# A graph network kernel on one core: the first layer in two merged stages, and other orders of work in the leave and logits stages

## Chip, core and metric
One core of a Trainium2 chip runs the program. The metric is the device time of one execution in microseconds (us); lower is better. A timed figure is the median of several runs.

## What is computed
100000 nodes with 128 features, 25000 edges sorted by their target `dst`. Four blocks, each on the layer-normalised, clipped x, are added to x one after another. The change touches the first layer of the first block:

```python
h = relu(layernorm(x))                       # 100000 x 128
for l in range(3):
    msg = relu(h[src] + edge_attr @ We[l] + be[l])
    z = h + segment_sum(msg, dst)
    z = relu(z @ W1[l] + b1[l]) @ W2[l] + b2[l]
    h = relu(batch_norm(z)) + 0.1 * h
x = x + h
```

The second block averages over source nodes three times, the third is an attention over edges with four heads (its logits, and their greatest value, are made in the stage `logits`), the fourth a weighted sum over edges.

## The kernel before
Only nodes at an edge get anything from a neighbour. So the kernel has a dense part, all nodes in 49 groups of 2048 (98 half blocks of 1024), features on the partitions in DRAM tensors `hd` and `zd`, and an edge part, 25 groups (GE) of 1024 edges, each with the target and the source rows of its edges (`xe`, `he`, `ze`). `agg` holds the sums per target. Engines have an instruction list each and wait for semaphores; within a list the order is as written. `stage()` ends in a barrier of all engines. Nothing is planned by costs: the order is that of the loops.

The first layer has four stages. `first(True)` (tiles fd_) goes over the 49 groups: loads of x on ScalarE's queue, layer norm on VectorE (`ln_sums`, L542 on, `ln_root` on ScalarE, L556, `ln_apply`, L566), transposes on TensorE (L731), relu on ScalarE (L717), first product (L741), relu (L756), second product (L750), statistics and copy of the product on VectorE (`z_out`, L768, L769, L772), stores of h and z on SP. Beside this GpSimd gathers the rows of x of all edges (L632, 16 gathers of 128 rows per edge group), looks up in a table where the source nodes stand (L647, 8 per group) and stores the rows to `xe` (L638). `first(False)` (fe_) normalises and turns those rows. `messages(0)` (m_) makes the messages and scans them per target (L1057). `layer(0, False)` (l0e_) gathers the sums of the sources (L781) and does both products for the edge rows.

Layers 1 and 2 have two stages each: `into` (i_), the target side of 25 edge groups with 36 dense half blocks spread over the 25 turns (class `Nodes`: `when` gives each turn its steps, early and late), and `sources` (o_), the source side with the other 62 half blocks. `into` of layer 1 also loads h of the sources into `h_src`, a tile that stays in SBUF to the end of layer 2, and has GpSimd look up the targets (L1268).

`leave` (v_) ends the block for the edge rows and does 16 half blocks of `Rest`, the dense end of the blocks. On each engine its turn is written as one list. TensorE: `turn_h(g-1)` (L1911), transposes of group g (L1924), `rest.pe_a` (mix transposes L1750, additions L1757 to L1763), `rest.pe_b`. ScalarE: `h_out(g-1)` (L1854), `rest.act_a`, root, units (L1847), `rest.act_b`, scaled rows xn (L1872). VectorE: L1885, `rest.dve_a`, additions x1 (L1893), sums, `rest.dve_b`, reciprocal. TensorE's transposes share two PSUM banks with `turn_h`.

`logits` (q_) has 28 turns: 16 gathers per group on GpSimd into two sets of `got_rows` (L2126), and on VectorE, in this order, the leaky relu `lr` of group g-2 (L2242) with the peak, additions (L2254), statistics (L2263), `rest.dve_a` (L1698 on), scale and the sources' rows (L2284), `qk` of g-1 (L2291), `rest.dve_b`. ScalarE's rows are L2222, its last copy of a turn (L2230) is what lr reads.

## Time and profile before
| | us |
|---|---|
| median of 3 runs | 7324.38 |
| their range | 7319.14 to 7325.55 |
| the profiled execution's own time | 7339.33 |
| its span | 7337.5 |
| busy: TensorE, VectorE, ScalarE, GpSimd | 4772.2, 4563.3, 3441.9, 2933.4 |
| first layer, four stages | 334.2 to 2033.8 |

The profile shows one execution. Durations in it are of that execution; the span goes from its first to its last instruction. PE is TensorE's products, PEld its weight loads, DVE VectorE, ACT ScalarE, POOL GpSimd, SP the engine that here issues transfers. Overlapping instructions of a group count once in its busy time, so a mean times a count can be more. PEclk is the clock granted to TensorE, as a share of the full one. A row of a windows view gives a stretch and its length, the busy time (and instructions) of PE, PEld, DVE, ACT and POOL, then PEclk, the mean busy share of the 16 DMA engines, and the GB/s they moved.

### The profile page before, as it was taken

The numbers are of one execution on the slowest core, as the hardware profiler recorded it, in microseconds if no ns is written. First come the engines' busy times: TensorE is split into PE (matmuls) and PEld (weight loads), VectorE is DVE, ScalarE is ACT, GpSimd is POOL, SyncE is SP. The second block draws the span as 40 slices with busy tenths as digits, with TensorE's granted clock in tenths as the row PEclk, the third lists the DMA queues.
The fourth block names the chain that finished last, engine by engine and source line by source line (L and its number), as shares of the span: only waits on it lengthen the run. The fifth ranks groups of instructions, "written<-read, shape, count | busy, mean of one in ns | idle before, by whom it ended". The sixth has DMA issues, their size and how long they took to land. (4 is left out here: it accounts for less than half of the span.)

```text
span 7337.5 us, 77544 instructions
## 1 busy us (share of the span) xinstructions
PE 4772.2 (65%) x18893; PEld 2899.3 (40%) x19075; DVE 4563.3 (62%) x12808; ACT 3441.9 (47%) x6467; POOL 2933.4 (40%) x2860
## 2 busy tenths in 40 slices
PE   4377772366766677767677565586675766565776
PEld 4333331223322233323233254465563444355664
DVE  3399995744456533366533366697886656577887
ACT  0133331221156655566655467575664555454332
POOL 6677772005565043200233100006676655100776
PEclk9988885558989888889988777798897888766998
DMA  4277774546689888889899887676796655554664
GB/s 61 57 276 266 275 265 145 184 164 206 224 301 351 327 277 296 280 322 340 309 317 317 307 314 281 243 259 235 236 319 220 234 213 204 205 181 154 197 207 148
DMA packets 614431, 1782.59 MB, mean 243 GB/s; under 512 B 172572, under 2 KB 176433, under 8 KB 604388
## 3 DMA queue, kind: packets, MB, share of 16 engines
q1 hardware_dynamic: 485072, 1492.69, 57.6%
q0 software_dynamic: 96800, 168.13, 7.9%
q10 hardware_dynamic: 32116, 116.80, 5.2%
q8 instruction: 163, 2.67, 0.1%
q14 instruction: 280, 2.29, 0.1%
HBM read 1009.59 MB, written 770.40 MB: 243 GB/s over the span
## 5 line engine op out<-in xcount | busy, mean ns | idle before, releaser
L1493 POOL DMA_INDIRECT o_sums<-agg,src_e x400 | 417.2, 1043 | 1377.7 <-POOLq L122 787.4
L2003 POOL DMA_INDIRECT a_sums<-agg,src_e x400 | 438.1, 1095 | 1015.3 <-POOLq L122 882.4
L1226 PE MATMUL psum<-o_d_hid,w 128*128 128x512 f32 x496 | 323.2, 787 | 267.0 <-ACT o_d_zo L1193 267.0
L781 POOL DMA_INDIRECT l0e_sums<-agg,src_e x200 | 199.1, 996 | 659.3 <-POOLq L122 520.8
L1207 DVE BATCH_NORM_STATS2 stat_all<-psum 128x6 f32<-128x512 f32 x392 | 261.1, 691 | 280.9 <-PE psum L1226 279.9
L781 POOL DMA_INDIRECT z_sums<-agg,src_e x200 | 215.5, 1077 | 493.5 <-POOLq L122 421.9
L1547 DVE TENSOR_TENSOR o_xs<-h_src,psum 128x512 f32<-128x512 f32 x100 | 64.6, 684 | 435.8 <-PE psum L1560 435.8
L1226 PE MATMUL psum<-i_d_hid,w 128*128 128x512 f32 x288 | 179.2, 755 | 199.8 <-ACT i_d_zo L1193 199.8
L2126 POOL DMA_INDIRECT q_got_rows<-x2d,dst_e x200 | 204.3, 1021 | 238.1 <-ACT q_xn L2222 154.8
L1226 PEld LDWEIGHTS psum<-o_d_hid,w 128*128 128x128 f32 x496 | 103.3, 230 | 448.5 <-issue 444.0
L1197 ACT ACTIVATE o_d_hid<-psum,cols 128x512 f32<-128x512 f32 x248 | 170.4, 687 | 213.6 <-PE psum L1226 205.4
L731 PE MATMUL psum<-ident,fd_xn 128*128 128x128 f32 x784 | 161.4, 342 | 167.4 <-DVE fd_xn L566 163.6
L741 PE MATMUL psum<-fd_h,w 128*128 128x512 f32 x392 | 249.5, 776 | 17.5 <-ACT fd_h L717 6.9
L1268 POOL DMA_INDIRECT dst_e<-table,gdst_i x200 | 218.3, 1092 | 100.5 <-issue 67.4
L731 PE MATMUL psum<-ident,fe_xn 128*128 128x128 f32 x400 | 104.8, 427 | 232.4 <-DVE fe_xn L566 228.7
L1220 PE MATMUL psum<-o_d_hin,w 128*128 128x512 f32 x496 | 248.8, 624 | 1.3
L404 POOL DMA_INDIRECT table<-num_i,put_i x200 | 205.6, 1028 | 84.3 <-issue 84.3
L2039 DVE TENSOR_TENSOR_SCAN a_run<-a_kept,a_run,a_h 128x512 f32<-128x512 bf16 x147 | 188.8, 1284 | 75.1 <-ACT a_h L2013 46.2
L632 POOL DMA_INDIRECT fd_rows<-in_x,gdst_i x200 | 201.0, 1005 | 86.0 <-issue 83.6
L2505 POOL DMA_INDIRECT out<-z_res,put_i x200 | 199.7, 998 | 78.6 <-issue 56.7
L1402 DVE TENSOR_TENSOR i_msg<-h_src,psum 128x512 f32<-128x512 f32 x100 | 68.1, 687 | 261.8 <-issue 168.0
L1187 ACT ACTIVATE o_d_zin<-o_d_zin,norm_c,norm_a 128x512 f32<-128x512 f32 x248 | 187.5, 804 | 89.1 <-DMA o_d_zin<-zd 88.8
(444 smaller groups left out, 15393.6 us busy)
## 6 DMA issues: line engine op xcount, KB each, us to landing
o_d_zin<-zd SPq DMA_DIRECT2D x124, 512.0 KB, 6.6
o_d_hin<-hd SPq DMA_DIRECT2D x124, 512.0 KB, 4.5
hd<-o_d_hin SPq DMA_DIRECT2D x124, 512.0 KB, 7.3
zd<-o_d_zo SPq DMA_DIRECT2D x124, 512.0 KB
hd<-fd_h SPq DMA_DIRECT2D x98, 512.0 KB
zd<-fd_z SPq DMA_DIRECT2D x98, 512.0 KB
fd_xin<-in_x ACTq DMA_DIRECT2D x97, 512.0 KB
agg<-a_rows SPq DMA_DIRECT2D x75, 512.0 KB, 3.1
```

Of the source, the lines that this page charges most:

```text
L404: pool.indirect_dma_start(table[:, :], bass.IndirectOffsetOnAxis(ap=put_i[:, t:t + 1], axis=0), num_i[:, t:t + 1], None, bounds_check=N - ...
L632: pool.indirect_dma_start(rows[:, 8 * k + t, :], None, x[:, :], bass.IndirectOffsetOnAxis(ap=of[:, g * 8 + t:g * 8 + t + 1], axis=0), boun ...
L731: t = pe.transpose(bank[0][:, c, j * P:(j + 1) * P], xn[:, 4 * c + j, :], ident[:, :])
L741: m = pe.matmul(bank[1][:, c, :], w1[:, l, :], h[:, c, :], start=True, stop=c not in masked)
L781: pool.indirect_dma_start(sums[:, t, :], None, of[:, :], bass.IndirectOffsetOnAxis(ap=src_e[:, c:c + 1], axis=0), bounds_check=LAST_ZR, oo ...
L1207: dve.bn_stats(stat_all[:, 2 * (self.first + m) + c, :], self.p2[:, c, :]).then_inc(self.counted, 1)
L1220: pe.matmul(self.p1[:, c, :], w1[:, l, :], self.hin[:, j % 3, c, :], start=True, stop=True).then_inc(self.mm1, 1)
L1226: pe.matmul(self.p2[:, c, :], w2[:, l, :], self.hid[:, c, :], start=True, stop=True).then_inc(self.mm2, 1)
L1268: pool.indirect_dma_start(dst_e[:, t:t + 1], None, table[:, :], bass.IndirectOffsetOnAxis(ap=gdst_i[:, t:t + 1], axis=0), bounds_check=N - ...
L1493: pool.indirect_dma_start(sums[:, g % 2, t, :], None, agg[0][:, :], bass.IndirectOffsetOnAxis(ap=src_e[:, c:c + 1], axis=0), bounds_check= ...
L2003: pool.indirect_dma_start(sums[:, g % 2, t, :], None, of[:, :], bass.IndirectOffsetOnAxis(ap=src_e[:, c:c + 1], axis=0), bounds_check=LAST ...
L2126: pool.indirect_dma_start(got_rows[:, g % 2, 8 * k + t, :], None, of[:, :], bass.IndirectOffsetOnAxis(ap=ids[:, c:c + 1], axis=0), bounds_ ...
```

## The change
The four stages of the first layer become two. `begin(0, 14)` (i_ again) has the target side: in each of 25 turns the gathers of x's rows (GpSimd), their stores to `xe` (SP), the norms of targets and sources, the messages, the scan, and both products of the targets; with it 28 half blocks of the dense first pass (class `FirstNodes`). ScalarE now scales the targets' rows (`apply_t`), VectorE the sources'. `sources(0, h_src, 14, 35)` has the look-ups, the gathers of the sums, the products of the sources, and 70 dense half blocks; it also loads `h_src`, so `into(1)` no longer does. The copy of the product is ScalarE's, and statistics go to `stat_all` at once. In `leave`, `turn_h` and `h_out` come later in the turn; in `logits`, `lr` and the peak go behind `qk`. Removed as a whole: `first`, `products`, `hidden`, `z_out`, `layer`, `messages` (above). The core of the rest:

```diff
--- before.py
+++ after.py
+    class FirstNodes:
...
+        def when(self, i, turns, late):
+            steps = self.n + 4
+            mine = range(i * steps // turns, (i + 1) * steps // turns)
+            half = (len(mine) + 1) // 2
+            return mine[half:] if late else mine[:half]
...
+        def act_step(self, act, j):
+            m = j - 4
+            for c in range(2 if self.has(m) else 0):
+                act.wait_ge(self.counted, 2 * m + c + 1)
+                reuse(act, self.stored_z[m % 2], 16 * (m // 2))
+                act.activation(self.zo[:, m % 2, c, :], self.prod[:, c, :], ACT.Copy).then_inc(self.z_ready, 1)
+            m = j - 2
+            for c in range(2 if self.has(m) else 0):
+                act.wait_ge(self.turned, 2 * m + c + 1)
+                reuse(act, self.stored_h[m % 3], 16 * (m // 3))
+                reuse(act, self.mm1, 2 * (m - 3) + c + 1)
+                act.activation(self.h[:, m % 3, c, :], self.turn_to[:, c, :], ACT.Relu).then_inc(self.h_ready, 1)
+            m = j - 3
+            for c in range(2 if self.has(m) else 0):
+                act.wait_ge(self.mm1, 2 * m + c + 1)
+                reuse(act, self.mm2, 2 * (m - 1) + c + 1)
+                act.activation(self.hid[:, c, :], self.prod[:, c, :], ACT.Relu, bias=b1[:, 0:1]).then_inc(self.hid_ready, 1)
+            if self.has(j):
+                act.wait_ge(self.var, j + 1)
+                ln_root(act, self.mv[:, j % 2, :, :], 8, self.sd)
...
+        def dve_step(self, dve, j):
+            m = j - 4
+            for c in range(2 if self.has(m) else 0):
+                dve.wait_ge(self.mm2, 2 * m + c + 1)
...
+                dve.bn_stats(stat_all[:, 2 * (self.first + m) + c, :], self.prod[:, c, :]).then_inc(self.counted, 1)
+            if self.has(j):
+                dve.wait_ge(self.loaded[j % 4], 16 * (j // 4) + 16)
+                reuse(dve, self.normed, 2 * (j - 2) + 2)
+                ln_sums(dve, self.steps, self.xin[:, j % 4, :, :], self.st, self.mv[:, j % 2, :, :], 8, self.var)
+            m = j - 1
+            if self.has(m):
+                at = self.first + m
+                dve.wait_ge(self.sd, m + 1)
+                reuse(dve, self.turned, 2 * (m - 2) + 2)
+                ln_apply(dve, self.steps, self.xn[:, m % 2, :, :], self.xin[:, m % 4, :, :], self.mv[:, m % 2, :, :], 8,
+                         self.normed, free_=free[:, 8 * at:8 * at + 8])
+
+        def pe_step(self, pe, j):
+            m = j - 2
+            for c in range(2 if self.has(m) else 0):
+                pe.wait_ge(self.normed, 2 * m + c + 1)
+                reuse(pe, self.h_ready, 2 * (m - 1) + c + 1)
+                for i in range(4):
+                    t = pe.transpose(self.turn_to[:, c, i * P:(i + 1) * P], self.xn[:, m % 2, 4 * c + i, :], ident[:, :])
+                t.then_inc(self.turned, 1)
+            m = j - 3
+            for c in range(2 if self.has(m) else 0):
+                pe.wait_ge(self.h_ready, 2 * m + c + 1)
+                reuse(pe, self.counted, 2 * (m - 1) + c + 1)
+                reuse(pe, self.z_ready, 2 * (m - 1) + c + 1)
+                pe.matmul(self.prod[:, c, :], w1[:, 0, :], self.h[:, m % 3, c, :], start=True, stop=True).then_inc(self.mm1, 1)
+            for c in range(2 if self.has(m) else 0):
+                pe.wait_ge(self.hid_ready, 2 * m + c + 1)
+                pe.matmul(self.prod[:, c, :], w2[:, 0, :], self.hid[:, c, :], start=True, stop=True).then_inc(self.mm2, 1)
...
+    def begin(first_group, n_groups):
...
+                for g in range(GE):
+                    s = g % 2
+                    for k, of in enumerate((gdst_i, src_i)):
+                        reuse(pool, normed_s if k else normed_t, 2 * (g - 2) + 2)
+                        reuse(pool, stored_x[s][k], 16 * (g // 2))
+                        for t in range(8):
+                            c = g * 8 + t
+                            pool.indirect_dma_start(got_rows[:, s, 8 * k + t, :], None, x[:, :],
...
+                def store_x(g):
+                    for k in range(2):
+                        sp.wait_ge(got[g % 2][k], 128 * (g // 2) + 128)
+                        sp.dma_start(edge_rows(xe, g * GRP + k * HALF), flat8(got_rows[:, g % 2, 8 * k:8 * k + 8, :]))\
+                          .then_inc(stored_x[g % 2][k], 16)
...
+                for g in range(GE):
+                    for j in nodes.when(g, GE, False):
+                        nodes.sp_step(sp, j)
+                    if g:
+                        store_r(g - 1)
+                    if g < GE - 1:
+                        load_a(g + 1)
+                        store_x(g + 1)
+                    store_h(g)
+                    if g:
+                        store_z(g - 1)
+                    for j in nodes.when(g, GE, True):
+                        nodes.sp_step(sp, j)
...
+                for g in range(GE):
+                    s = g % 2
+                    for c in range(2):
+                        act.wait_ge(turned_s, 2 * g + c + 1)
+                        reuse(act, stored_hs[s], 16 * (g // 2))
+                        act.activation(hs[:, s, c, :], bank[0][:, c, :], ACT.Relu).then_inc(hs_ready, 1)
+                    if g:
+                        z_out(g - 1)
+                    for c in range(2):
+                        act.wait_ge(turned_t, 2 * g + c + 1)
+                        reuse(act, stored_ht[s], 16 * (g // 2))
+                        act.activation(ht[:, s, c, :], bank[0][:, 2 + c, :], ACT.Copy).then_inc(ht_ready, 1)
+                    for j in nodes.when(g, GE, False):
+                        nodes.act_step(act, j)
+                    for c in range(2):
+                        act.wait_ge(pre_ready, 2 * g + c + 1)
+                        act.activation(msg[:, c, :], msg[:, c, :], ACT.Relu, bias=be[:, 0:1]).then_inc(msg_ready, 1)
+                    root(g + 1)
+                    for c in range(2):
+                        act.wait_ge(turned, 2 * g + c + 1)
+                        reuse(act, stored_r, 16 * g)
+                        act.activation(rows[:, c, :], bank[0][:, c, :], ACT.Copy).then_inc(row_ready, 1)
+                    apply_t(g + 1)
+                    for c in range(2):
+                        act.wait_ge(mm1, 2 * g + c + 1)
+                        reuse(act, stored_z, 16 * g)
+                        act.activation(hid[:, c, :], bank[0][:, 2 + c, :], ACT.Relu, bias=b1[:, 0:1]).then_inc(hid_ready, 1)
+                    for j in nodes.when(g, GE, True):
+                        nodes.act_step(act, j)
...
+                for g in range(GE):
+                    s = g % 2
+                    if g:
+                        z_count(g - 1)
+                    for j in nodes.when(g, GE, False):
+                        nodes.dve_step(dve, j)
+                    for c in range(2):
+                        dve.wait_ge(hs_ready, 2 * g + c + 1)
+                        dve.wait_ge(mm_w, 2 * g + c + 1)
+                        reuse(dve, mm1, 2 * (g - 1) + c + 1)
+                        dve.tensor_tensor(msg[:, c, :], hs[:, s, c, :], bank[0][:, c, :], ALU.add).then_inc(pre_ready, 1)
+                    sums_of(g + 1)
+                    dve.wait_ge(loaded_k, 16 * g + 16)
+                    for c in range(2):
+                        dve.wait_ge(msg_ready, 2 * g + c + 1)
+                        reuse(dve, turned, 2 * (g - 1) + c + 1)
+                        reuse(dve, x_ready, 2 * (g - 1) + c + 1)
+                        reuse(dve, scanned, 2 * g + c)
+                        prior = run[:, 0, CH - 1:CH] if c else run[:, 1, CH - 1:CH] if g else begun[:, :]
+                        dve.tensor_tensor_scan(run[:, c, :], kept[:, c, :], msg[:, c, :], prior,
+                                               ALU.mult, ALU.add).then_inc(scanned, 1)
+                    for c in range(2):
+                        dve.wait_ge(ht_ready, 2 * g + c + 1)
+                        dve.wait_ge(scanned, 2 * g + c + 1)
+                        dve.tensor_tensor(msg[:, c, :], ht[:, s, c, :], run[:, c, :], ALU.add).then_inc(x_ready, 1)
+                    apply_s(g + 1)
+                    for j in nodes.when(g, GE, True):
+                        nodes.dve_step(dve, j)
+                z_count(GE - 1)
...
+                for g in range(GE):
+                    if g:
+                        second(g - 1)
+                    turn_x(g, 1)
+                    pe.wait_ge(loaded_a, 16 * g + 16)
+                    turn_x(g, 0)
+                    for c in range(2):
+                        pe.wait_ge(hs_ready, 2 * g + c + 1)
...
+                    for c in range(2):
+                        pe.wait_ge(scanned, 2 * g + c + 1)
+                        for i in range(4):
+                            t = pe.transpose(bank[0][:, c, i * P:(i + 1) * P], run[:, c, i * P:(i + 1) * P], ident[:, :])
+                        t.then_inc(turned, 1)
+                    pe.wait_ge(loaded_m, 16 * g + 16)
+                    for c in range(2):
+                        pe.wait_ge(x_ready, 2 * g + c + 1)
+                        pe.matmul(bank[0][:, 2 + c, :], w1[:, 0, :], msg[:, c, :], start=True, stop=False)
+                        pe.matmul(bank[0][:, 2 + c, :], big0[:, :], mask[:, c, :], start=False, stop=True).then_inc(mm1, 1)
+                    for j in nodes.when(g, GE, True):
+                        nodes.pe_step(pe, j)
+                second(GE - 1)
...
-                    if l == 1:
-                        sp.dma_start(wide(h_src, g), he[:, bass.ds(g * GRP + HALF, HALF)]).then_inc(loaded_s, 16)
...
+                def look(g):
+                    for t in range(8 * g, 8 * g + 8 if not l and g < GE else 8 * g):
+                        pool.indirect_dma_start(src_e[:, t:t + 1], None, table[:, :],
+                                                bass.IndirectOffsetOnAxis(ap=src_i[:, t:t + 1], axis=0),
+                                                bounds_check=N - 1, oob_is_err=False).then_inc(looked[g % 2], 16)
+
+                look(0)
                 for g in range(GE):
+                    look(g + 1)
+                    if not l:
+                        pool.wait_ge(looked[g % 2], 128 * (g // 2) + 128)
                     for k in range(2):
                         reuse(pool, turned, 2 * (g - 2) + k + 1)
...
+                def load_s(g):
+                    if not l and g < GE:
+                        reuse(sp, x_ready, 2 * (g - 4) + 2)
+                        sp.dma_start(wide(h_src, g), he[:, bass.ds(g * GRP + HALF, HALF)]).then_inc(loaded_s[g % 4], 16)
+
+                for g in range(3):
+                    load_s(g)
                 nodes.sp_begin(sp)
...
@@ -1855,12 +1821,12 @@

                 units(0)
                 for g in range(GE):
-                    if g:
-                        h_out(g - 1)
                     for j in rest.when(g, GE):
                         rest.act_a(act, j)
                     act.wait_ge(var_ready, g + 1)
                     ln_root(act, mv, 8, sd_ready)
+                    if g:
+                        h_out(g - 1)
                     if g < GE - 1:
                         units(g + 1)
                     for j in rest.when(g, GE):
@@ -1906,25 +1872,24 @@
                 def turn_h(g):
                     for c in range(2):
                         pe.wait_ge(normed, 2 * g + c + 1)
-                        pe.wait_ge(x1_ready, 4 * g + c + 1)
+                        pe.wait_ge(x1_ready, 4 * min(g + 1, GE - 1) + c + 1)
                         for i in range(4):
                             t = pe.transpose(bank[0][:, c, i * P:(i + 1) * P], xn[:, 4 * c + i, :], ident[:, :])
                         t.then_inc(turned_h, 1)

                 for g in range(GE):
-                    if g:
-                        turn_h(g - 1)
                     for c in range(U):
                         pe.wait_ge(h3_ready, 4 * g + c + 1)
                         if c < 2:
-                            reuse(pe, h_ready, 2 * (g - 1) + c + 1)
-                        else:
-                            reuse(pe, x1_ready, 4 * (g - 1) + c + 1)
+                            reuse(pe, h_ready, 2 * (g - 2) + c + 1)
+                        reuse(pe, x1_ready, 4 * (g - 1) + c + 1)
                         for i in range(4):
                             t = pe.transpose(bank[0][:, c, i * P:(i + 1) * P], hin[:, g % 2, c, i * P:(i + 1) * P], ident[:, :])
                         t.then_inc(turned, 1)
                     for j in rest.when(g, GE):
                         rest.pe_a(pe, j)
+                    if g:
+                        turn_h(g - 1)
                     for j in rest.when(g, GE):
                         rest.pe_b(pe, j)
                 turn_h(GE - 1)
...
                 for g in range(TURNS):
-                    m = g - 2
-                    for c in range(2 if has(m) else 0):
-                        dve.wait_ge(raw_ready, 2 * m + c + 1)
-                        dve.scalar_tensor_tensor(lr[:, m % 2, c, :], lr[:, m % 2, c, :], 0.2, lr[:, m % 2, c, :], ALU.mult,
...
                         dve.tensor_tensor(qk[:, c, :], qk[:, c, :], bank[0][:, 2 + c, :], ALU.mult).then_inc(qk_ready, 1)
+                    m = g - 2
+                    for c in range(2 if has(m) else 0):
+                        dve.wait_ge(raw_ready, 2 * m + c + 1)
+                        dve.scalar_tensor_tensor(lr[:, m % 2, c, :], lr[:, m % 2, c, :], 0.2, lr[:, m % 2, c, :], ALU.mult,
+                                                 ALU.max).then_inc(lr_ready, 1)
+                    if has(m):
...
-    first(True)
-    first(False)
-    messages(0)
-    layer(0, False)
-    batch_norm(0)
-    INTO = 18
+    INTO = (14, 18, 18)
+    begin(0, INTO[0])
     with ExitStack() as held:
         h_src = held.enter_context(nc.sbuf_tensor("h_src", [P, GE, 2, CH], F32))
-        for l in range(1, LAYERS):
-            into(l, h_src, 0, INTO)
-            sources(l, h_src, INTO, GD - INTO)
+        for l in range(LAYERS):
+            if l:
+                into(l, h_src, 0, INTO[l])
+            sources(l, h_src, INTO[l], GD - INTO[l])
             batch_norm(l)
```

## Rows read from the trace of the kernel before
**Rows 1.** Windows: stretch, us, busy us by engine; clock, DMA share, GB/s
```profile
334.20:1099.40 765.20, 578.58 (x1568) 266.42 (x1568) 713.38 (x2794) 279.72 (x491) 590.46 (x609) 0.86 0.76 265
1099.40:1161.40 62.00, 0.00 (x0) 0.00 (x0) 0.00 (x0) 0.00 (x0) 39.60 (x42) 0.52 0.31 67
1161.40:1438.30 276.90, 104.75 (x400) 70.50 (x400) 231.02 (x1150) 66.94 (x150) 0.00 (x0) 0.58 0.53 190
1438.30:1670.50 232.20, 142.89 (x300) 61.36 (x300) 101.13 (x127) 65.93 (x100) 0.00 (x0) 0.58 0.47 156
1670.50:2033.80 363.30, 253.43 (x837) 125.82 (x850) 155.90 (x277) 60.82 (x100) 199.15 (x200) 0.94 0.66 217
2041.20:2566.70 525.50, 349.59 (x826) 146.87 (x838) 311.13 (x447) 332.39 (x516) 218.33 (x200) 0.88 0.93 338
3127.00:3616.60 489.60, 343.61 (x825) 143.60 (x838) 311.11 (x447) 329.96 (x516) 0.00 (x0) 0.90 0.92 336
3616.60:4169.80 553.20, 396.17 (x896) 166.89 (x896) 189.20 (x300) 306.67 (x472) 208.87 (x200) 0.87 0.90 307
4177.20:4701.00 523.80, 275.58 (x1576) 236.62 (x1592) 330.97 (x1096) 341.29 (x745) 0.00 (x0) 0.73 0.77 288
```

**Rows 2.** Groups by line, GpSimd, 340:1099 (busy us, mean ns | idle before)
```profile
L632 POOL DMA_INDIRECT fd_rows<-in_x,src_i x187 | 186.5, 997 | 57.0 <-issue 57.0
```

**Rows 3.** Groups by line, GpSimd, 1099.4:1161.4
```profile
L632 POOL DMA_INDIRECT fd_rows<-in_x,src_i x14 | 13.9, 995 | 4.3 <-issue 4.3
```

**Rows 4.** Groups by line, VectorE, 334.2:1161.4
```profile
L769 DVE COPY fd_z<-psum 128x512 f32<-128x512 f32 x196 | 131.4, 671 | 0.0
...
L772 DVE TENSOR_SCALAR stat_all<-fd_zst 128x24 f32<-128x24 f32 x49 | 12.6, 258 | 0.0
```

**Rows 5.** Groups by line, ScalarE, the same stretch
```profile
L756 ACT ACTIVATE fd_hid<-psum,cols 128x512 f32<-128x512 f32 x196 | 134.7, 687 | 135.6 <-PE psum L741 135.6
L717 ACT ACTIVATE fd_h<-psum 128x512 f32<-128x512 f32 x196 | 115.5, 597 | 199.3 <-PE psum L731 152.4 <-DMA hd<-fd_h 44.6 <-issue 2.0
```

**Rows 6.** Timeline of the logits stage (start us, us, engine, line, [idle before <-releaser])
```profile
5979.83 1.88 PE L2314 MATMUL psum<-q_h,wq 128*128 128x512 f32 x4
...
5981.43 2.14 DVE L2284 TENSOR_SCALAR q_xn<-q_x,q_mv 128x128 f32<-128x128 f32 x8
...
5985.68 3.17 ACT L2222 ACTIVATE q_xn<-q_got_rows,q_mv 128x128 f32<-128x128 f32 x8
...
5989.62 0.99 POOL L2126 DMA_INDIRECT q_got_rows<-x2d,dst_e  x1 [12.68 <-ACT q_xn L2222]
...
5990.64 1.04 PE L2308 MATMUL psum<-ident,q_xn 128*128 128x128 f32 x8
...
5995.52 1.32 DVE L2242 SCALAR_TENSOR_TENSOR q_lr<-q_lr 128x512 f32<-128x512 f32 x2 [9.19 <-ACT q_lr L2230]
...
5999.95 1.65 DVE L2263 BATCH_NORM_STATS2 q_st<-q_got_rows 128x6 f32<-128x128 f32 x8
...
6004.99 1.94 PE L1750 MATMUL psum<-ident,q_d_xn 128*128 128x128 f32 x8 [8.24 <-DVE q_d_x L1698]
...
6029.51 1.32 DVE L2242 SCALAR_TENSOR_TENSOR q_lr<-q_lr 128x512 f32<-128x512 f32 x2 [9.19 <-ACT q_lr L2230]
```

**Rows 7.** Groups by line, VectorE, 1438.3:1670.5
```profile
L1057 DVE TENSOR_TENSOR_SCAN m_run<-m_kept,m_run,m_msg 128x512 f32<-128x512 bf16 x25 | 32.1, 1284 | 3.3
```

**Rows 8.** The tile of the gathered rows in the dense stage
```profile
DMA to landing us min/median/max: 3.0/4.6/8.8
```

**Rows 9.** Waits of the leave stage, 4200:4680 (us, times, longest)
```profile
PE psum L1911 <- ACT v_xn L1872: 218.1, 46, 16.3
DVE v_x L1893 <- PE psum L1924: 105.8, 63, 10.5
```

**Rows 10.** Waits of the logits stage, 5600:6345
```profile
DVE q_lr L2242 <- ACT q_lr L2230: 188.9, 28, 10.3
```

**Rows 11.** The tile of the gathered rows in logits (ns min/median/max, first and last start)
```profile
L2126 POOL DMA_INDIRECT q_got_rows<-agg,src_e x200: 992/997/1307, 5610.7 to 6281.1; - x100
```

644 lines of the change are left out of this document (219 added, 425 removed).

## The prediction
> **What bounds the kernel now.** I read the stage table first, then the groups by line of the stages that the change rewrites, then waits and one turn of the logits stage in order of time. Stages run one after another. In the table [rows 1] the reader is to see how long each lasts and that hardly any fills an engine. The first layer is the stages from 334.2 to 2033.8: 1699.6 us. In its dense stage VectorE is busy 713.4 of 765.2 us, its bound. Then GpSimd works on alone for 62.0 us, the others having no instruction. The three edge stages behind, 276.9, 232.2 and 363.3 us, hold VectorE for 231.0, 101.1 and 155.9 us and ScalarE for under 67 each. So the first layer does its dense work and its edge work in turn, where the later layers' two stages do them side by side. GpSimd has a pace of its own: a gather every 1.30 us beside a busy VectorE ((186.5 + 57.0)/187) [rows 2], and every 1.30 with the others silent ((13.9 + 4.3)/14) [rows 3].
>
> **Prices.** The new code has neither VectorE's product copy (131.4 us) nor its copy of statistics (12.6), so a dense half block of 1024 nodes costs VectorE (713.4 - 131.4 - 12.6)/98 = 5.81 us [rows 1, 4]. It costs ScalarE two relus at 0.60, two at 0.69 and two product copies at 0.60 (by the relu's row), 3.8, some 4.1 with the root [rows 5]. It costs TensorE 8 transposes, 1.04, and four products, 1.88 for two: 4.8 us [rows 6].
>
> **begin: 25 turns, 28 half blocks in 32 steps.** An edge group costs VectorE 16 statistics 3.3 (1.65 for 8), 8 scalings 2.14 [rows 6], some eight small operations 1.5 (estimated), four additions at 0.66 (1.32 for two), two scans 2.56 [rows 7], two product statistics taken as additions, 1.3: 13.5 us. With 28/25 of 5.81 it is busy 20.0 per turn; GpSimd 16 x 1.30 = 20.8. I take neither as the bound but the order of the work. One turn, counted from the end of z_count(g-1): VectorE does its early step to 5.9, pre to 7.3, sums_of(g+1) to 11.7. Meanwhile TensorE turns x and weighs to 4.6 and does its step to 9.2; ScalarE's step ends at 8.5, the messages at 10. VectorE scans to 14.3, adds ht to 15.7, has reciprocal and scale at 16.1. Now apply_t(g+1), 3.17 us on ScalarE, stands ahead of hid(g): to 19.3, first hid 20.0, second product 21.0, z_count to 22.7. VectorE, done with apply_s at 18.2, waits 2.9 of it. In 7 turns a late step fills that wait, but ScalarE's and TensorE's late steps stand ahead of the second product: 27.9. The mean is 24.2; with 0.8 for hops between engines I take 25. Ahead of the turns lie 16 gathers 20.8 and 4.6 to landing [rows 8], around them norms and tail, 14: 39 in all. **25 x 25 + 39 = 665**; bounds are 560 (turns of 20.8) and 889 (34.0, from one lr to the next in the logits stage, which gathers and normalises alike [rows 6]).
>
> **sources(0): 25 turns, 70 half blocks.** By the prices above VectorE does 2.8 x (5.81 + 0.53, the dense stage's own gap per half, 51.8/98) + 1.4 for xs = 19.2; at the next xs it waits for TensorE's second edge product and transposes, 1.9 + 0.5: 21.6. GpSimd's 8 look-ups and 8 gathers take 20.8, TensorE 3.8 x 4.8 = 18.2, ScalarE 13.9. The first turn waits for 20 gathers and their landing, 30. **25 x 21.6 + 30 + 5 = 575**; bounds 550 (20.8) and 660 (25, a whole step of TensorE not covered). DMA is close behind. The second into stage moves 336 GB/s x 489.6 us = 164.5 MB at a share of 0.92: 2.74 us per MB at full share [rows 1]. Here 260 transfers of 0.52 MB take 373, and 400 gathers at 0.34 (the second sources stage has 498 us of share for 157 MB, 429, and 200 gathers) 137: 510, or 548 at a share of 0.93. In begin the same sum gives 500. In begin the stores of x's rows move from GpSimd to SP, and the dense loads from ScalarE's queue to SP: some 12 issues a turn at 0.4, 5 of 25 us. SP waits for the gathers of g+1 ahead of storing h of g; by the loop above they have landed some 7 us before the turn begins, so nothing queues behind. The first layer: 1699.6 - 665 - 575, **-460**.
>
> **into(1)** drops 25 loads of 0.52 MB, and VectorE's wait for them. It takes 525.5 us, the same stage without them 489.6 [rows 1]; that difference, 35.9, also has GpSimd's 200 look-ups, which stay. **-32** (0 to -36).
>
> **leave.** TensorE begins a turn with turn_h(g-1) and waits there for ScalarE's rows, 218.1 us in 46 waits; behind it VectorE waits 105.8 for the transposes [rows 9]. Afterwards turn_h stands behind pe_a, and h_out behind the root, and both waits lose their cause; turn_h has a new one, the turn's own first two additions of VectorE, made while TensorE is at pe_a. What is late next is ScalarE: units 2.9, Rest 10.6, rows 3.2, h_out and root 1.5 (by rows 5, 6), and some 3 of waiting for TensorE's additions, 21 a turn, with DMA at 20 (13 transfers, 6.8 MB). The share of 0.77 over 523.8 us is 403, 434 at 0.93 [rows 1]. **-60** (0 to -90).
>
> **logits.** VectorE begins a turn with lr(g-2) and waits for ScalarE's last copy, in all 188.9 us in 28 times [rows 10]. In the turn from 5995.5 to 6029.5 the chain is plain [rows 6]: VectorE had stood 9.19, so TensorE's mix transposes stand 8.24 for VectorE, and GpSimd had stood 12.68 for ScalarE. Behind qk the operand is a turn old; what waits for lr, the store and the peak, is not needed in the turn. The turns of 34.0 us become some 27.5, now a loop of ScalarE's last copy, TensorE's transposes and additions (10) and ScalarE's work behind (17). 15 such turns would give 95; the short ones without Rest lengthen, as gathers run less far ahead. **-80** (0 to -160: from 5610.7 to 6281.1 [rows 11] lie 392 gathers, at least 510 us). No work is added, so I set no loss.
>
> **Sum** against the profiled execution: 7339.3 - 460 - 32 - 60 - 80 = 6707. It ran 15 above the median of the runs, 7324.4, so **6693**.
>
> TensorE's granted clock is 0.58 in the two edge stages [rows 1]: there it ran largely at 1.2 GHz. With 14 to 18 us of work in turns of 22 to 25 I cost it at 2.4 GHz; at the other level its step in sources would be 9.6 us and the stage TensorE-bound, which the dense stage's 0.86 speaks against.
>
> **Rivals.** (a) The forecast, 6560 to 6800: 0.60.
> (b) *Serial turns*: begin's turns are 34.0 and sources' 25, since norms, message, scan and product pass from engine to engine: 889 + 660, 7002 in all. For: rows 6. Against: a third of that turn hung on lr, which begin hasn't. A begin of 29 a turn gives 6793. 0.10.
> (c) *The gathers' pace everywhere*: 560, 550, into -36, leave -90, logits -160: 6449, or half way, 6570. Against: but for the dense one no stage here comes near one engine's bound. 0.12.
> (d) *The reordered stages give nothing*, as the wait comes back at the next point of the order: 6833. 0.11.
> (e) *Slower gathers*: if each scaling of VectorE held GpSimd up for its 0.27 us, 17 a turn in begin and 22 in sources, GpSimd's turns would be 25.4 and 26.8: 675 and 705, 6833 in all. Against: rows 2 and 3, the same 1.30 us with VectorE and without. 0.04.
> (f) *Slower than before*: gathers and work alternate, as GpSimd refills a set of got_rows only once it is normalised and SP, which stands in order, has stored it. Turns are then 20.8 + 4.6 + 25 and 20.8 + 4.6 + 21.6, 97 together: 2500 for the first layer, 7950 in all. It decides once the two turns pass (1699.6 + 172 - 74)/25 = 72 together, against 46.6. Against: with the same two sets GpSimd in logits runs so far ahead that it stands 12.68 us. 0.03.
>
> The Trainium skill ("SBUF — State Buffer", Who interferes with whom) says that VectorE's scalings between SBUF tiles can hold a port pair that GpSimd needs to write descriptors, and that it then waits fully; this speaks against the change, and by it the sum is (e)'s. The trace doesn't show that cost: the dense stage has the same scalings and kept 1.30 us a gather.
>
> **How the numbers follow.** The time is (a)'s. The range, 6570 to 6850, leaves out the far ends of (b), (c) and (f). A measurement here tells 0.2%, 15 us, from no change. Faster 0.96, same 0.01, slower 0.03.
>
> **What would show it.** Right: begin 665 and sources(0) 575 long; in begin VectorE's longest wait at z_count; the v_xn and the lr waits gone; leave's DMA share over 0.85. Wrong: gathers spaced over 1.30; begin's turns near 34; as long a wait as before at leave's additions or at logits' reciprocal.

## The result, and the profile after

The changed kernel takes 6604.13 us (median of 4, 6593.16 to 6613.93), the kernel before 7324.97 in the same measurement: a ratio of 0.9015 [0.8998, 0.9031]. The forecast was 6693 us. The profiled execution took 6593.16 us, with a span of 6591.3.

Windows of the changed kernel: stretch, length, busy us of each engine, granted clock, DMA share, GB/s. In order: begin, sources(0), into(1), leave, logits, and four full turns of leave (turns with dense work in them). The first four rows stand against [rows 1].

```profile
332.60:960.10 627.50, 403.75 (x1375) 208.84 (x1398) 485.42 (x1731) 355.22 (x722) 412.65 (x401) 0.89 0.73 254
960.10:1546.60 586.50, 459.63 (x1520) 222.45 (x1520) 451.81 (x1872) 312.77 (x590) 398.63 (x400) 0.95 0.73 255
1554.00:2050.30 496.30, 346.31 (x825) 145.12 (x838) 311.10 (x447) 330.33 (x516) 217.84 (x200) 0.90 0.92 331
3643.70:4051.30 407.60, 257.67 (x1576) 212.86 (x1592) 323.64 (x1096) 334.97 (x745) 0.00 (x0) 0.81 0.93 373
4945.00:5611.60 666.60, 466.84 (x1998) 305.87 (x2016) 435.53 (x1559) 395.37 (x891) 417.21 (x401) 0.84 0.67 235
3767.00:3833.80 66.80, 53.77 (x340) 44.15 (x344) 62.71 (x216) 66.80 (x153) 0.00 (x0) 0.90 1.02 421
```

Measured from the start of one stage to the start of the next, the time went here:

| stage | before | after | change | predicted |
|---|---|---|---|---|
| first layer | 1699.6 | 1214.0 (begin 627.5, sources(0) 586.5) | -485.6 | -460 (665, 575) |
| into(1) | 525.5 | 496.3 | -29.2 | -32 |
| leave | 527.9 | 407.6 | -120.3 | -60 |
| logits | 755.1 | 666.6 | -88.5 | -80 |
| all else | | | -22.6 | 0 |
| span | 7337.5 | 6591.3 | -746.2 | -632 |

Of "all else", 11 us are into(2), whose code is unchanged. Its length in the profiles of all runs below is anywhere from 478 to 494 us with the same instructions, so this is no gain of the change.

The waits tell what holds each rewritten stage. Columns: the engine and tile that waits, what it waited for, us in all, times, longest. First begin, 340 to 950:

```profile
PE psum L1173 <- DVE i_run L1127: 116.5, 50, 13.7
...
DVE stat_all L1099 <- PE psum L1157: 77.5, 48, 9.3
```

VectorE's longest wait is at z_count, the product statistics (L1099), 77.5/25 = 3.1 us a turn, as forecast (2.9). But for the first and last few turns, the message additions (L1118) start every 22.2 or 22.3 us in turns without a late step and every 27.0 to 27.8 with one.

Sources(0), 970 to 1540:

```profile
ACT o_d_zo L844 <- DVE stat_all L870: 100.4, 47, 3.3
...
PE psum L896 <- ACT o_d_zo L844: 62.6, 69, 2.8
...
DVE o_xs L1513 <- issue: 59.9, 23, 4.9
```

But for the first and last few turns, the xs additions follow each other every 22.0 to 22.4 us, mostly 22.1; VectorE stands 59.9/23 = 2.6 us ahead of each ("issue" is where the trace shows no releaser; the experiment on TensorE's order shows which it was; in the steady turns it is mostly 2.4). Leave, 3660 to 4040, beside [rows 9]:

```profile
PE psum L1887 <- DVE v_hin L1851: 75.7, 24, 15.0
...
PE psum L1877 <- ACT v_xn L1838: 27.4, 11, 6.2
```

TensorE's wait for ScalarE's rows fell from 218.1 to 27.4 us, and VectorE's at the additions of x, 105.8 before, is gone from the list of all its waits there. What took their place is the last line of the windows: in four full turns ScalarE is busy 66.80 of 66.80 us. One turn of it, in order of time (start, us, line, operation, count):

```profile
3799.56 2.96 ACT L1813 ACTIVATE v_zin<-v_zin,norm_c,norm_a 128x512 f32<-128x512 f32 x4
3802.38 3.22 ACT L1645 ACTIVATE v_d_xn<-v_d_x,v_d_mv 128x128 f32<-128x128 f32 x8
3805.46 3.22 ACT L1652 ACTIVATE v_d_x<-v_d_x,v_d_mv 128x128 f32<-128x128 f32 x8
3808.54 3.22 ACT L1838 ACTIVATE v_xn<-v_x,v_mv 128x128 f32<-128x128 f32 x8
3811.62 1.55 ACT L1619 ACTIVATE v_d_zin<-v_d_zin,norm_c,norm_a 128x512 f32<-128x512 f32 x2
...
3815.33 1.11 ACT L1820 ACTIVATE v_h<-psum 128x512 f32<-128x512 f32 x2
3816.28 2.27 ACT L1813 ACTIVATE v_zin<-v_zin,norm_c,norm_a 128x512 f32<-128x512 f32 x3
```

No line has an idle bracket. The durations add up to 18.2 us, but the turn, from L1813 to L1813, is 16.72: each group starts some 0.15 us before the one ahead has ended. Logits, 4945 to 5611, beside [rows 10]:

```profile
DVE q_x L2208 <- DMA q_got_rows<-agg,src_e: 109.0, 12, 23.4
DVE q_mv L2232 <- ACT q_mv L2173: 92.0, 25, 6.2
...
POOL q_got_rows L2091 <- ACT q_xn L2187: 66.8, 15, 10.9
```

The wait at lr, 188.9 us before, is gone. The wait at the reciprocal (q_mv), which the prediction had named as a sign of being wrong if it stayed as long as before, has grown from 64.5 to 92.0:

```profile
DVE q_mv L2278 <- ACT q_mv L2208: 64.5, 25, 4.6
```

From one addition to q_x (L2208) to the next, the 15 turns with Rest in the steady part were 32.4 to 33.9 us and are now 22.7 to 26.1, mostly 24.8: 129 us less. The three turns without Rest, 15.6 each before, are 28.6, 28.3 and 24.6: 35 us more. The 109.0 us of VectorE's waits for gathered rows lie in the first seven groups (77 us) and at the ends of those three turns (12.3, 11.7 and 6.9); in the turns with Rest there is none over 0.8. What holds these is a loop of ScalarE and TensorE. One turn (start, us, engine, line; the bracket is idle time and what ended it):

```profile
5154.42 1.06 ACT L2195 ACTIVATE q_lr<-psum 128x512 f32<-128x512 f32 x2
5155.14 1.94 PE L2273 MATMUL psum<-ident,q_xn 128*128 128x128 f32 x8 [4.24 <-ACT q_lr L2195]
...
5163.92 0.60 ACT L1630 ACTIVATE q_d_x<-psum 128x512 f32<-128x512 f32 x1 [2.05 <-PE psum L1729]
...
5179.08 1.05 ACT L2195 ACTIVATE q_lr<-psum 128x512 f32<-128x512 f32 x2
```

TensorE's transposes wait for ScalarE's last copy (L2195), ScalarE's next copy of Rest waits for TensorE's additions (L1729), and ScalarE's work behind it ends with the last copy of the turn, 24.7 us after the one before.

### The profile page after: what moved, and what is told of

It is laid out like the page before. It is cut to its first block and busy times, and to the rows that moved or that the text cites. A ratio compares the mean times of both kernels' runs of the same rounds, so it can differ in the third digit from the quotient of the medians.

```text
span 6591.3 us, 76375 instructions
## 1 busy us (share of the span) xinstructions
PE 4498.5 (68%) x18682; PEld 2770.9 (42%) x18875; DVE 4287.8 (65%) x12063; ACT 3628.3 (55%) x6938; POOL 2922.2 (44%) x2810
## 5 line engine op out<-in xcount | busy, mean ns | idle before, releaser
L1447 POOL DMA_INDIRECT o_sums<-agg,src_e x600 | 618.9, 1032 | 1400.2 <-POOLq L122 746.4
L1513 DVE TENSOR_TENSOR o_xs<-h_src,psum 128x512 f32<-128x512 f32 x150 | 97.0, 684 | 549.0 <-PE psum L1526 489.1
L938 POOL DMA_INDIRECT i_got_rows<-in_x,gdst_i x200 | 201.0, 1005 | 117.7 <-issue 84.4
L1434 POOL DMA_INDIRECT src_e<-table,src_i x200 | 199.4, 997 | 118.8 <-issue 60.3
L938 POOL DMA_INDIRECT i_got_rows<-in_x,src_i x200 | 211.0, 1055 | 60.9 <-issue 57.3
L2091 POOL DMA_INDIRECT q_got_rows<-agg,src_e x200 | 208.7, 1043 | 60.9 <-issue 60.9
L2040 PE MATMUL psum<-ident,a_run 128*128 128x128 f32 x600 | 118.7, 331 | 169.9 <-DVE a_run L2004 169.8
```

The source lines that it names most:

```text
L938: pool.indirect_dma_start(got_rows[:, s, 8 * k + t, :], None, x[:, :], bass.IndirectOffsetOnAxis(ap=of[:, c:c + 1], axis=0), bounds_check= ...
L1434: pool.indirect_dma_start(src_e[:, t:t + 1], None, table[:, :], bass.IndirectOffsetOnAxis(ap=src_i[:, t:t + 1], axis=0), bounds_check=N - ...
L1447: pool.indirect_dma_start(sums[:, g % 2, t, :], None, agg[0][:, :], bass.IndirectOffsetOnAxis(ap=src_e[:, c:c + 1], axis=0), bounds_check= ...
L2091: pool.indirect_dma_start(got_rows[:, g % 2, 8 * k + t, :], None, of[:, :], bass.IndirectOffsetOnAxis(ap=ids[:, c:c + 1], axis=0), bounds_ ...
```

## The experiments

Theory from the profile above: each rewritten stage is a loop of dependent work between engines with one place where it stands, and the parts add up. Rivals, stage by stage: transfers hold leave, GpSimd's gathers hold the edge stages, conflicts between VectorE and GpSimd over their access to SBUF lengthen them. Ratios are to the kernel before. leave_no_store, leave_no_units and ports have one execution each, so they are read by the lengths of their stages.

**undo_leave** puts leave's old order back, with the waits that belong to it, and nothing else: turn_h ahead of the transposes and pe_a, h_out ahead of act_a and the root. TensorE's part:

```diff
                 for g in range(GE):
+                    if g:
+                        turn_h(g - 1)
                     for c in range(U):
...
                     for j in rest.when(g, GE):
                         rest.pe_a(pe, j)
-                    if g:
-                        turn_h(g - 1)
```

> The kernel after with the leave stage as before. If the gain of leave is the order alone, its stage goes back from 407.6 us to about 528 and the whole is some 120 us over the kernel after (6604 to about 6724), ratio to before about 0.918; the waits of TensorE for ScalarE's rows (v_xn) are back at some 218 us. Rival: leave also got faster by something that the first layer left behind (data placement, DMA state); then the stage stays well under 528.

6731.27 us (6728.52 to 6743.22), 0.918 [0.9165, 0.9195] against 0.9015 with the change. Leave is 526.9 us, and both waits of [rows 9] are back:

```profile
PE psum L1877 <- ACT v_xn L1838: 218.2, 46, 16.3
DVE v_x L1859 <- PE psum L1890: 105.2, 60, 10.5
```

The order alone is worth leave's 119 us.

**undo_logits** puts the old order of logits back (lr of g-2 first, in ScalarE's and VectorE's turn).

> The kernel after with the logits stage as before. If the order alone is its gain, the stage is back from 666.6 us to about 755, the whole about 6692, ratio about 0.914, and VectorE's wait at lr is back at some 189 us. Rival: part of the 88 us came from elsewhere; then the whole stays under 6670.

6712.12 us (6694.61 to 6728.61), 0.9153 [0.913, 0.9176]; logits is 759.0 us, with both of the old waits:

```profile
DVE q_lr L2207 <- ACT q_lr L2195: 175.8, 24, 10.4
POOL q_got_rows L2091 <- ACT q_xn L2187: 160.8, 21, 13.0
```

So the two undone orders bring back 119 us of leave and 92 of logits, all of what the stage table shows for them (120.3 and 88.5). By the ratios they are worth 0.0165 and 0.0138 of the kernel before, 121 and 101 us. The parts add up.

**leave_no_store** leaves out leave's 50 stores of x, 26 MB, so the later stages read old rows.

```diff
-                    reuse(sp, stored_x[s3], 32 * (g // 3))
+                    reuse(sp, x1_ready, 4 * (g - 3) + 4)
...
                 def store_x(g):
                     sp.wait_ge(x1_ready, 4 * g + 4)
-                    for k in range(2):
-                        sp.dma_start(edge_rows(xe, ...), flat8(x1[...]))...
```

> The kernel after; the leave stage leaves out its stores of x to the edge rows (50 transfers, 26 MB of 152). Theory: after the reordering leave is bound by DMA (share 0.93); without the stores the stage falls from 407.6 us to 345 to 365, where ScalarE's 335 us of work are next. Rival: the order of work bounds it, then it stays over 395 and the share falls to about 0.8.

6613.33 us; the window of leave:

```profile
3662.20:4070.10 407.90, 258.22 (x1576) 216.31 (x1592) 323.68 (x1096) 335.00 (x745) 0.00 (x0) 0.81 0.81 308
```

Transfers fell from 373 to 308 GB/s, their share from 0.93 to 0.81, and the stage stayed at 408 us, turn by turn. So transfers at a share of 0.93, and at 1.02 in the full turns, had not held it.

**leave_no_units** leaves out the last layer's normalisation and relu of zin in leave, four of ScalarE's operations a turn.

```diff
                 def units(g):
-                    for c in range(U):
-                        act.wait_ge(loaded_z[g % 2], 16 * (g // 2) + 16)
-                        act.activation(zin[:, g % 2, c, :], ..., ACT.Relu, ...).then_inc(unit_ready, 1)
+                    pass
...
-                        dve.wait_ge(unit_ready, 4 * g + c + 1)
+                        dve.wait_ge(loaded_z[g % 2], 16 * (g // 2) + 16)
```

> The changed kernel without the last normalisation and relu of zin in the leave stage: ScalarE's four 512-column operations a turn, 2.96 us, are left out, and VectorE adds zin as it was loaded. If ScalarE sets leave's turns (busy 66.8 of 66.8 us in four turns with dense work, no waits): those go from 16.7 to 15.6 to 16.0 us, where VectorE's 15.7 us come next, and the stage from 407.6 to 385 to 397. If the transfers set them (share 1.02 in the same four turns): no change, 405 to 410. If TensorE's chain with VectorE sets them: no change either, with ScalarE now waiting some 3 us a turn.

6584.59 us; leave is 384.7 us and its full turns are 15.6, as the theory of ScalarE had it. The next bound shows in a window of five of them, VectorE at 78.45 of 80.00 us beside ScalarE's 65.09:

```profile
3760.00:3840.00 80.00, 65.04 (x435) 56.23 (x441) 78.45 (x274) 65.09 (x156) 0.00 (x0) 0.93 1.02 420
```

So VectorE's pace lies 1.1 us a turn below ScalarE's.

**ports** adds two VectorE operations of 512 columns to each turn of sources(0), which read h_src and write a tile of their own: additions of two SBUF operands in odd turns, scalings of one in even ones.

```diff
+                    for c in range(2 if not l else 0):
+                        if g % 2:
+                            dve.tensor_tensor(extra[:, c, :], h_src[:, g, 0, :], h_src[:, g, 1, :], ALU.add)...
+                        else:
+                            dve.tensor_scalar(extra[:, c, :], h_src[:, g, 0, :], 1.0, None, ALU.mult)...
```

> The kernel after; sources of layer 0 has two extra VectorE operations per turn whose results nobody reads: in odd turns additions of two SBUF tiles of 512 columns, in even turns scalings of one SBUF tile of 512 columns. Theory from the trace after: only operations with two SBUF inputs hold up GpSimd's gathers (35 of 35 long gathers in begin lay under a scan), so the gathers and look-ups under the additions last over 1.1 us, those under the scalings 1.00. Rival one: both forms do. Rival two: neither, and the long gathers in begin have another cause. The stage gets some 10 to 30 us longer.

6646.78 us; sources(0) is 619.5 us, 33 more. (With its code as in the changed kernel that stage takes 586.5 to 592.5 us in the profiles here, so the edit cost 27 to 33.) The trace of the added operations:

```profile
L1518 DVE TENSOR_TENSOR o_extra<-h_src x10: 684/688/692, 1107.9 to 1296.7; 128x512 f32<-128x512 f32 x10
...
L1521 DVE TENSOR_SCALAR o_extra<-h_src x8: 419/427/641, 1132.8 to 1273.5; 128x512 f32<-128x512 f32 x8
```

At 0.69 and 0.43 us they are on average 1.1 us a turn, 28 in 25 turns. Nearly all of it came out in the time, so VectorE's own work lies on the path of that stage, and GpSimd, whose 16 gathers of 1.30 us leave 1.3 us of a turn to spare, doesn't set it. Gathers over 1.08 us were 9 of the 19 that overlapped an addition (up to 1.51 us) and 1 of 21 that overlapped a scaling. This looks like a difference between the two forms, but the last section shows that it is one of when the gathers began.

**hid_first** has ScalarE do begin's two message copies ahead of apply_t(g+1).

```diff
-                    apply_t(g + 1)
                     for c in range(2):
                         act.wait_ge(mm1, 2 * g + c + 1)
                         ...
+                    apply_t(g + 1)
```

> The changed kernel, with ScalarE in begin doing the two message copies hid(g) ahead of the eight scalings apply_t(g+1), so that TensorE's second product and VectorE's z_count need not wait 3.1 us for those scalings. Loop theory (a turn of begin is the chain scale, apply_t, hid, second product, z_count): turns without a late step go from 22.2 to 20.8 to 21.3 us (GpSimd's sixteen gathers, about 20.8, come next), those with one from 27.1 to 24.5 to 26, begin from 627.5 to 590 to 612 us, the kernel from 6604 to 6570 to 6590, VectorE's wait for z_count from 3.1 us a turn to under 1. Rival (the wait only moves): VectorE or TensorE then waits as long for apply_t's rows at the scan or at the transposes, turns stay at 22 to 22.5 and begin within 5 us of 627. A second rival (GpSimd's pace already sets the turn): no change either, but GpSimd has no wait for ScalarE left.

6615.06 us (6608.76 to 6624.11), 0.902 [0.9002, 0.9039]: no gain. Begin is 629.0 us. Half of the theory held: turns without a late step are mostly 20.3 to 21.7 us instead of 22.2. But those with one, 27.0 to 27.8 us before, are 28.9 to 31.9 but for one, and gave it all back. In the turn from 609.16 one sees how. TensorE:

```profile
621.92 1.04 PE L889 MATMUL psum<-ident,i_d_xn 128*128 128x128 f32 x8
626.50 2.60 PE L896 MATMUL psum<-i_d_h,w 128*128 128x512 f32 x4 [3.55 <-ACT i_d_zo L844]
...
631.71 1.88 PE L1157 MATMUL psum<-i_hid,w 128*128 128x512 f32 x4
```

and VectorE behind it:

```profile
632.77 0.70 DVE L1099 BATCH_NORM_STATS2 stat_all<-psum 128x6 f32<-128x512 f32 x1 [5.06 <-PE psum L1157]
```

The eight scalings now stand between the message copies and ScalarE's late step. TensorE's late products wait 3.55 us for that step, and the second message product (L1157) is queued behind them. Neither of the expectations named this: the wait moved, but only in the late turns.

**turn_ahead** has TensorE in sources transpose the sums of g+1 ahead of the second edge product of g.

```diff
                 for g in range(GE):
-                    (wait for the sums of g, 8 transposes into bank 0)
...
+                    turn_sums(g + 1)
                     for c in range(2):
                         pe.wait_ge(hid_ready, 2 * g + c + 1)
```

> The changed kernel, with TensorE in the sources stages transposing the sums of edge group g+1 ahead of the second edge product of g, so that VectorE's xs finds its operand ready. If the turn of 22.1 us in the first sources stage is VectorE's work plus the 2.6 us for which it stands at xs (the prediction's term): turns go to 20.8 to 21.3, where GpSimd's gathers hold them, the stage from 586.5 to 560 to 572 us, the kernel to 6570 to 6590; the later sources stages gain under 10 us each. Rival (the transposes then stand for the gathers' landing and hold up the second product): turns stay at 22 to 23 and VectorE waits at the product's count instead.

6564.49 us (6557.58 to 6576.71), 0.8957 [0.8937, 0.8977], a little more than expected. Sources(0) is 558.8 us, 27.7 less, with turns of 20.3 to 21.9, and GpSimd now goes from gather to gather without a pause; the wait of 59.9 us ahead of xs is gone from the list. So it was TensorE's transposes, as the prediction had put it. The two later sources stages, 545.7 and 551.3 us against 548.8 and 551.4, gained next to nothing.

**source_first** has GpSimd gather the source rows ahead of the destination rows in logits.

```diff
-                    for k, (ids, of) in enumerate(((dst_e, x2d), (src_e, agg[0]))):
+                    for k, ids, of in ((1, src_e, agg[0]), (0, dst_e, x2d)):
```

> The changed kernel, with GpSimd in the logits stage gathering the source rows of a group ahead of the destination rows. Theory: after the change the turn of logits is 24.8 us because the query rows of q_x wait for gathers (109 us in 12 waits), which run no further ahead than the set of rows that ScalarE last normalised; with the rows that VectorE needs first gathered first, that wait falls under 40 us, turns to 23 to 24 and the stage from 666.6 to 620 to 645. Rival (a loop of ScalarE's copies and TensorE's transposes sets the turn, and the wait is only slack inside it): the wait moves to q_mv or to the rows gathered last and the stage stays within 8 us of 666.

6569.61 us (6566.94 to 6573.26), 0.8961 [0.8944, 0.8977]; logits is 630.4 us, 36.2 less. The wait of 109.0 us at q_x is gone; of the gathers there remain

```profile
DVE q_st L2217 <- DMA q_got_rows<-x2d,dst_e: 51.0, 7, 9.2
```

But the turns did not go to 23 to 24, as expected: those with Rest are 24.2 to 26.1 as before, but for the first. The stage's gain is elsewhere. The three turns without Rest fell from 28.6, 28.3 and 24.6 us to 16.6, 16.3 and 17.6, 31 us together, and VectorE's first rows are there 10 us sooner. TensorE's transposes wait for ScalarE's last copy as they did:

```profile
5279.22 1.80 PE L2273 MATMUL psum<-ident,q_xn 128*128 128x128 f32 x8 [4.34 <-ACT q_lr L2195]
```

So the gathers' order held the turns without Rest, and the turns with it keep their loop of ScalarE and TensorE. The length of the stage alone would have borne out a theory of the turns that their starts refute.

**together_14, _12, _10**: the last two edits, and hid_first only in turns without a late step, with 14, 12 and 10 dense blocks of the first layer in begin.

```diff
+                    late = list(nodes.when(g, GE, True))
+                    if late:
+                        apply_t(g + 1)
                     (message copies)
+                    if not late:
+                        apply_t(g + 1)
...
-    INTO = (14, 18, 18)
+    INTO = (12, 18, 18)
```

> The changed kernel with three edits together: TensorE's sums of g+1 transposed ahead of the second edge product (sources), source rows gathered first (logits), and in begin the two message copies ahead of apply_t(g+1) only in the 18 turns without a late step (the run with it in all turns had 20.5 to 21.5 us in those instead of 22.2, but 28 to 31 instead of 27.1 in the seven others, and gained nothing). If that reading of begin is right: ordinary turns near 21.0, late ones stay at 27 to 27.5, begin 627.5 to 600 to 615 us; sources(0) 555 to 563 and logits 627 to 634 as when done alone; the kernel 6500 to 6535, since the parts add up. Rival (in begin what an ordinary turn wins the next late turn gives back, because GpSimd's gathers are behind the loop): late turns 28 and more, begin over 620, the kernel over 6535.

> As together_14, with 12 dense blocks in begin instead of 14, so 28 steps in 25 turns (3 late steps) and 78 steps in sources(0). If a late step costs a begin turn about 6 us and sources(0) is held by GpSimd's gathers with VectorE at 20.2 us of a turn of 20.9 (by 6.34 us a half block and 1.4 for xs): begin 14 to 26 us shorter than in together_14, sources(0) within 8 us of it, the kernel 6480 to 6520. Rival (VectorE or TensorE sets the sources turn once the transposes are ahead): sources(0) grows by 20 to 28 us and eats it.

> As together_14, with 10 dense blocks in begin: 24 steps in 25 turns, no late step, and 82 steps in sources(0), where VectorE then has about 78 x 6.34 / 25 + 1.4 = 21.2 us a turn, over GpSimd's 20.9. Begin loses its seven long turns: 560 to 580 us. Sources(0) becomes VectorE's: 565 to 590 us. The kernel 6475 to 6525, near together_12 on either side. Rival (GpSimd still sets both): begin 560 to 575, sources(0) 556 to 562, the kernel under 6480.

| | time, us | ratio | begin | sources(0) | logits |
|---|---|---|---|---|---|
| together_14 | 6526.93 (6519.11 to 6536.01) | 0.8906 [0.8888, 0.8923] | 617.5 | 558.0 | 629.6 |
| together_12 | 6523.16 (6517.67 to 6535.1) | 0.8909 [0.8891, 0.8927] | 589.5 | 581.4 | 629.6 |
| together_10 | 6539.0 (6527.42 to 6543.11) | 0.892 [0.8901, 0.8938] | 581.2 | 598.6 | 629.8 |

All three beat both kernels; their own intervals overlap. Alone the two had given -40 and -35, and begin gives 10 more in together_14; the whole is -77, 8 short of their sum, which the intervals, some 13 us to either side, allow. together_14 is within its expected 6500 to 6535; together_12 and together_10 are over theirs, and together_10 misses its ranges for begin and sources(0) as well. In together_14 begin missed its expectation by 2.5 us: its late turns, though they keep ScalarE's old order, are 27.3 to 29.6 but for one. Why isn't settled. On how to share out the dense blocks, together_12's rival was right. Moving two dense blocks (4 half blocks) out of begin saved 28 us there and cost 23 in sources(0), though no engine was full in it:

```profile
917.50:1498.90 581.40, 477.27 (x1584) 232.50 (x1584) 476.77 (x1976) 321.54 (x618) 399.41 (x400) 0.94 0.77 269
```

The starts of xs show it. Away from the ends of the stage, a turn with three dense steps takes 20.3 to 22.3 us in these runs, mostly 20.3 to 20.9. One with a fourth takes 25.9 to 31.2. With 14 blocks in begin, 74 steps in 25 turns never put four in one; with 12 there are 78, so three such turns; with 10 there are 82, and seven. An average of 20.2 us of VectorE a turn, from which this was expected to be free, doesn't exist in any turn.

## Why the prediction was right, and where it was not

**Begin**, 665 against 627.5. The loop was the right one, drawn from the end of one z_count to the next: 22.7 was 22.2, 27.9 was 27.1, and the wait at z_count 2.9 was 3.1. Two thirds of what was off is the 0.8 us for hops between engines, put on top of a turn whose terms already were starts and ends as traced; the rest of it is the terms themselves. From the first to the last message addition the 24 turns took 571.0, 23.8 each against 25, which is 29 of the 37 us. What remains is head and tail, 56.5 against 64. In the 18 ordinary turns the next bound is near: in hid_first they reached 20.5, and GpSimd's pauses of 0.9 us in them are gone.

**Sources(0)**, 575 against 586.5. Steady turns of 22.1 against 21.6; xs's wait in them 2.4, as forecast; the first xs stands 27.8 us after the start against 30. So VectorE's part of the turn was 19.7, not 19.2, and this half microsecond a turn is the difference. Both the wait (turn_ahead) and the place of VectorE on the path (ports) were shown.

**Into(1)**, -32 against -29.2. The size agrees, within a spread of 489 to 503 us of this stage in the runs; that the loads are its cause is not shown by a run of its own.

**Leave** is the step that failed: -60 with a bound of -90, and -120.3. Its cause was right, as undo_leave shows, and so was "what is late next is ScalarE", as leave_no_units shows; the size of the turn was not. 21 us were taken for a full turn, 16.7 is measured. Two terms make up the difference. Durations of ScalarE's groups were added, 18.2 us, where their starts are 16.7 apart. Some 3 us of waiting for TensorE's additions were put on top; in the full turns nothing of it is left. How -60 follows from a turn of 21 the prediction doesn't show. And the bound of -90 was no bound: it took for granted that the transfers' 403 us of full share stay 403 and hold the stage at a share of 0.93. In the changed leave the 152 MB went at just that share, but were 379 us of it, 2.49 us per MB (the prediction's 20 us of transfers a turn used 2.74, from another stage), and leave_no_store shows that even so they were no limit.

**Logits**, -80 against -88.5, is near in sum by two sizes that were both too small, which is luck. The loop of ScalarE's last copy, TensorE's transposes and additions, and ScalarE again was the right one for the turns with Rest, and still holds them. That is read from the trace; no run changes this loop. It takes 24.7 us in the turn shown: TensorE's part 8.8 and ScalarE's 15.2, where 10 and 17 had been taken. So the 15 turns gave 129 us instead of 95. The turns without Rest did lengthen, because the gathers run less far ahead, as source_first shows; but the 15 us left for them were 35. The reciprocal's longer wait, 92.0 us, which would have counted against the prediction by its own signs, stands inside this loop: the root it waits for (L2173) is in ScalarE's list behind the copy that waits for TensorE. The stage got shorter all the same, so as a sign it was ill chosen.

**Nothing for all else**, and it was -22.6, half of it into(2)'s own spread.

**The sum**: +37 (begin), -11.5 (sources), -3 (into), +60 (leave), +8.5 (logits), and some 23 of the rest make the forecast 114 us too long in span; in medians it was 6693 - 6604 = 89, as the profiled run before lay 15 above its median and the one after 11 below.

**The rivals.** (b) serial turns: turns of 22.2 and 22.1 refute them. (c) came true for leave alone, where it went beyond its -90; logits stayed at -125 of its -160 even with the gathers reordered. (d) is refuted by both undone orders. (f): begin and sources together turn in 44 to 49 us. (e), slower gathers, is refuted as priced: GpSimd's turns of 16 gathers are 20.5 to 22.6 us in begin, not 25.4. But its effect exists in small, told in the last section: it costs GpSimd about 0.5 us a turn in begin. TensorE's granted clock was 0.89 in begin and 0.95 in sources(0), near the full clock at which the prediction had costed its work.

## What to carry to other kernels

Where an in-order queue waits for another engine's late result, ask whether anything in this turn needs that result; if not, put it behind what others wait for, and then look for what becomes the loop: here one such move was worth 119 us, and the three made after the change another 77. Read turns from their starts and not only a stage from its length: an edit can win for another reason than the one it was made for. Size the new turn from start to start of an engine's groups, not from the sum of their durations, and don't take a share of busy DMA engines for a bound. Work that is dealt out in whole steps costs by the fullest turns: a fourth step cost 5 us and more where the average said there was room, and an order that helps turns with one step can lose as much in those with two.

## What the runs showed of the hardware

**A gather waits out a VectorE operation that runs as it begins, if that operation has two SBUF inputs or is a scaling from SBUF to SBUF.** One stretch of begin (start, us):

```profile
612.30 2.70 DVE L1127 TENSOR_TENSOR_SCAN i_run<-i_kept,i_run,i_msg 128x512 f32<-128x512 bf16 x2
612.66 1.73 POOL L938 DMA_INDIRECT i_got_rows<-in_x,src_i  x1 [0.30 <-issue]
614.70 1.11 POOL L938 DMA_INDIRECT i_got_rows<-in_x,src_i  x1 [0.30 <-issue]
...
616.47 2.14 DVE L1092 TENSOR_SCALAR i_xn<-i_got_rows,i_mv 128x128 f32<-128x128 f32 x8
617.41 1.03 POOL L938 DMA_INDIRECT i_got_rows<-in_x,src_i  x1 [0.30 <-issue]
```

A gather takes 1.00 us. Of 400 in begin 35 took over 1.08; all 35 overlapped a scan (L1127). 34 of them began under a scan with 0.30 to 0.92 us left of it, and the more was left the longer they took: 1.11 us with 0.30 left, 1.38 with 0.58, 1.73 with 0.92, so 0.8 us and what was left. The 31 that overlapped a scan and were not slow began ahead of it (23), just as it started (2), or with under 0.25 us of it left (6). In ports nine of the ten gathers that began under an added addition of two SBUF tiles were slow, 1.19 us with 0.32 left to 1.51 with 0.64, and none of the nine that began ahead of one.

Scalings do it too, but are short. In begin they last 0.34 us; 17 of the 21 gathers that began under one had 0.16 or 0.17 us of it left and took 1.03 to 1.04 us, the others 1.00 to 1.01. Of the nine that began under an added scaling of ports, six had 0.04 us left and two began just as it started; the only one that could tell had 0.38 left and took 1.25. So ports, which was made to tell the two forms apart, doesn't, and one gather is thin ground for the wide scaling. Statistics, and additions that read PSUM, never did it: 79 gathers of begin and sources(0) began under one with over 0.3 us left, and none took over 1.01.

The mean gather of begin is 1.03 us instead of 1.00, so the cost is small: 16 gathers take 21.4 us beside the scans instead of 20.6. The Trainium skill ("SBUF — State Buffer", Who interferes with whom) says that a VectorE instruction with two SBUF inputs contends with a GpSimd instruction that reads SBUF, since its second input comes through the shared read interface. The trace agrees, if a gather counts as such a reader by its indices; that the indices are the cause was not tried.

**A core's transfers reached 421 GB/s** in leave's full turns, at a share of 1.02, with ScalarE, not the transfers, as the bound. The highest mean of a whole stage was 338 before [rows 1] and is 373 in the changed kernel.
